# A graph network's edge pass: exact tiles of 128 edges, summed transposed at a loaded node offset

**Trace summary.** How to read it: one execution, slowest core, us unless ns; L and a number is a source line. 1 busy time by engine, 2 the same in 40 slices (tenths; PEclk the granted TensorE clock), 3 DMA queues, 4 the chain that set the end, 5 groups by cost and what they waited for, 6 DMA issues and landing times. The chain is left out here.

```text
span 2555.1 us, 60334 instructions
## 1 busy us (share of the span) xinstructions
PE 1990.4 (78%) x17839; PEld 1664.5 (65%) x17839; DVE 1796.6 (70%) x5072; ACT 1481.0 (58%) x4592; POOL 1760.9 (69%) x1699
## 2 busy tenths in 40 slices
PE   4678788787887877778788788787887878876777
PEld 2557666676666766667666666665666766765777
DVE  6578687787777767768777687776777777766322
ACT  3556566575666656657666576665665666654000
POOL 1577777777777777777777777777777777773001
PEclk8899989999999998999989999899999999988988
DMA  5443433434334343343343433434334343344956
GB/s 157 138 149 100 137 108 99 147 99 129 117 98 149 97 133 112 97 147 99 111 135 98 148 98 114 132 97 146 99 97 148 97 125 120 98 159 155 408 211 278
DMA packets 164595, 343.70 MB, mean 135 GB/s; under 512 B 100089, under 2 KB 113796, under 8 KB 157997
## 3 DMA queue, kind: packets, MB, share of 16 engines
q1 hardware_dynamic: 108490, 228.72, 25.0%
q0 software_dynamic: 54304, 112.49, 16.7%
q10 hardware_dynamic: 1616, 0.62, 0.1%
HBM read 293.52 MB, written 48.95 MB: 134 GB/s over the span
## 5 line engine op out<-in xcount | busy, mean ns | idle before, releaser
L912 POOL DMA_INDIRECT work<-y_table,rows x1666 | 1737.3, 1043 | 519.5 <-issue 507.4
L1101 PE MATMUL bank<-cell_hot,low_hot 128*128 128x400 bf16 (+1 forms) x3920 | 828.5, 345 | 290.0 <-DVE low_hot L962 284.1
L959 DVE TENSOR_SCALAR cell_hot<-cell_key,cell_of 128x784 bf16<-128x784 f16 x1960 | 795.2, 429 | 0.0
L1101 PEld LDWEIGHTS bank<-cell_hot,low_hot 128*128 128x128 bf16 x3920 | 380.3, 101 | 508.8 <-ACT over_junk L1038 168.1
L1021 ACT ACTIVATE msgs<-msgs 128x512 f32<-128x512 f32 (+1 forms) x441 | 268.3, 608 | 643.6 <-DVE msgs L972 630.3
L972 DVE TENSOR_TENSOR msgs<-bank,work 128x512 f32<-128x512 f32 (+1 forms) x441 | 289.2, 656 | 461.1 <-DMA work<-y_table,rows 457.3
L1069 PE MATMUL bank<-msgs,hot 128*128 128x129 f32 x3332 | 468.7, 283 | 146.7 <-DVE agg L698 118.2
L1069 PEld LDWEIGHTS bank<-msgs,hot 128*128 128x128 f32 x3332 | 438.4, 197 | 196.9 <-ACT msgs L1021 170.0
L1081 PEld LDWEIGHTS bank<-wm_bot,edges_T 128*128 128x128 f32 x3332 | 471.7, 207 | 50.0 <-issue 11.1
L1081 PE MATMUL bank<-wm_bot,edges_T 128*128 128x128 f32 x3332 | 486.8, 292 | 9.8 <-ACT edges_T L1007 9.1
L1038 ACT ACTIVATE over_junk<-bank,neg_exact 128x400 bf16<-128x400 f32 (+1 forms) x784 | 461.3, 588 | 0.0
(11 more groups left out here) (144 smaller groups left out, 980.2 us busy)
## 6 DMA issues: line engine op xcount, KB each, us to landing
work<-in_edge_attr SPq DMA_DIRECT2D x49, 2176.0 KB
work<-adjacency SPq DMA_DIRECT2D x14, 3136.0 KB, 13.3
adjacency<-cells SPq DMA_DIRECT2D x49, 784.0 KB
work<-y_table,rows POOLq DMA_INDIRECT x1666, 2.6
agg<-adjacency SPq DMA_DIRECT2D x5, 3136.0 KB, 12.2
keys<-fields SPq DMA_DIRECT2D x392, 7.5 KB
y_table<-agg SPq DMA_DIRECT2D x7, 448.0 KB, 3.0
out_nodes<-cell_hot POOLq DMA_DIRECT2D x12, 256.0 KB, 6.7
```

The source lines that it names most:

```text
L912: pool.indirect_dma_start(gathered[:, q, t, :], None, y_table[:, :], bass.IndirectOffsetOnAxis(ap=rows[:, q, 0, t:t + 1], axis=0))\
L959: dve.tensor_scalar(cell_hot[:, n % 2, t, :], cell_key[:, :], cell_of[:, q, n, t:t + 1], None, ALU.is_equal)
L1101: last = pe.matmul(cell_bank[h][:, 0:hi - lo], low_hot[:, w % 2, t, :], cell_hot[:, w % 2, t, lo:hi], start=t == 0, stop=t == WK - 1)
```

**Timings so far.**

| quantity | before |
|---|---|
| time, median of 3 runs | 2563.99 us (2563.24 to 2566.2) |
| profiled execution, its own span | 2555.1 us |
| PE busy | 1990.4 us (78%) |
| VectorE (DVE) busy | 1796.6 us (70%) |
| GpSimd (POOL) busy | 1760.9 us (69%) |
| ScalarE (ACT) busy | 1481.0 us (58%) |

**Computes.**

```python
h = relu(layernorm(x))
# layer 0
msg = relu(concat([h[src], edge_attr]) @ W_msg + b_msg)
mean = segment_sum(msg, dst) / max(count(dst), 1)[:, None]
u = layernorm(concat([h, mean]) @ W_upd + b_upd) * gamma + beta
x = x + relu(u + h)
# layer 1, with a self loop on every node
h = relu(layernorm(x))
def conv(h, W, b):
    z = (h @ W) * dinv[:, None]
    return (segment_sum(z[src], dst) + z) * dinv[:, None] + b   # dinv = 1 / sqrt(count + 1)
out = x + conv(relu(conv(h, W1, b1)), W2, b2)
```

**Patch.** The host now lays the inputs out: `src` and `dst` by tiles of 128 edges, 32 tiles an iteration (49 iterations, 27 tiles in the last), the edge features transposed, and the first node of each 1024 edges. Tiles no longer overlap, so the edges of an iteration aren't those of one node tile. The transposes on PE and their copies on ScalarE are gone. A scatter now gives features x 48 nodes, summed in PSUM over two groups (1024 edges), and VectorE adds it into `aggT` at a node offset that it loads into a register. The adjacency is made in windows of 8 nodes (16 an iteration, two in each of eight groups), with three one-hots of 392 and three of 128 for each; the one-hot of the low part is made by three `tensor_scalar` in place of one `tensor_tensor`. Cells are copied by pairs of windows. The count of a node tile's edges is taken from its cells by 49 matmuls of one column, the update follows two iterations behind, the first stage is reordered, and the tests for the exact path stand at the end.

```diff
 @block.gpsimd
-    at_least(pool, added, k * NG - NG)
-    for n, (j, c) in enumerate(GROUPS):
-        for t in range(j, j + c):
+    for n, c in enumerate(groups_of(k)):
+        if not is_first(k, 1):
+            pool.wait_ge(added, k * NG - NG + (n + 1))
+        for t in range(c):
             pool.indirect_dma_start(...)
 @block.vector
+    def one_hots(k, q, w):
+        at_least(dve, half_done, k * WINDOWS + (w - 1))
+        for t in range(WK):                       # WK = 3
+            dve.tensor_scalar(cell_hot[:, w % 2, t, :], cell_key[:, :], cell_of[:, q, w, t:t + 1], None,
+                              ALU.is_equal)
+        for t in range(WK):
+            last = dve.tensor_scalar(low_hot[:, w % 2, t, :], iota_b[:, :], keys[:, q, w, t, 2:3], None,
+                                     ALU.is_equal)
+        last.then_inc(cell_hots, 1)
+    def add_sums(k, s):
+        dve.wait_ge(scattered, min((s + 1) * SG, sum(c > 0 for c in groups_of(k))) + k * NG)
+        first = dve.value_load(firsts_i[0:1, bass.ds(k, 1), s:s + 1]...)
+        to = aggT[:, bass.ds(first, SPAN)]        # SPAN = 48
+        dve.tensor_tensor(to, to, acc[:, 0:SPAN], ALU.add).then_inc(sum_added, 1)
     def emit(k, q, i):
         for n, c in enumerate(groups):
             at_least(dve, scattered, k * NG + (n - 1))
-            dve.tensor_tensor(hot[:, b, 0:c, :], over(iota[:, :], c), wide(dst_loc..., P), ALU.is_equal)
+            dve.tensor_tensor(hot[:, b, 0:c, :], over(iota[:, 0:SPAN], c), wide(dst_loc..., SPAN), ALU.is_equal)
-            for t in range(WK):                   # WK = 5, windows of 16 nodes
-                dve.tensor_scalar(cell_hot[:, n % 2, t, :], cell_key[:, :], cell_of[:, q, n, t:t + 1], ...)
-                between(k, q, i, more, n, t)
-            dve.tensor_tensor(low_hot[:, n % 2, :, :], ...).then_inc(cell_hots, 1)
+            one_hots(k, q, 2 * n)
+            degree(k, n)
+            update(k, n)
+            ...
             dve.wait_ge(products, k * NG + (n + 1))
-            dve.wait_ge(group_in[q][n], i * 16 * c + 16 * c)
+            dve.wait_ge(group_in[n], k * (16 * GT) + 16 * c)
             dve.tensor_tensor(msgs..., pm[b]..., gathered..., ALU.add).then_inc(added, 1)
+            one_hots(k, q, 2 * n + 1)
 @block.tensor
     def scatter(...):
         for t in range(c):
-            last = pe.matmul(acc[:, 0:D + 1], hot[:, 1 - b, t, :], msgs[:, 1 - b, t, :], ...)
+            last = pe.matmul(acc[:, 0:SPAN], msgs[:, b, t, :], hot[:, b, t, :], ...)
     def emit(...):
         for n, ... in enumerate(groups):
-            if 1 <= n <= WINDOWS:
-                half(k, n - 1, 0)
-            pe.wait_ge(copied, k * NG + (n + 1))
+            half(k, 2 * n)                        # waits for cell_hots of window 2n
             at_least(pe, added, k * NG + (n - 1))
             for t in range(c):
-                last = pe.matmul(pm[b]..., edges_T[:, b, t * P:t * P + P], wm_bot[:, :], ...)
+                last = pe.matmul(pm[b]..., edge_in[:, at:at + P], wm_bot[:, :], ...)
             last.then_inc(products, 1)
-            transpose_group(k, q, i, n + 1)
-            if 1 <= n <= WINDOWS:
-                half(k, n - 1, 1)
-            scatter(k, b, n)                      # scatters group n - 1
-            update_pe(pe, k, n)
+            half(k, 2 * n + 1)
+            scatter(k, n - 1)
+            degree(k, q, n)                       # 49 matmuls of one column, in group 1
+            update(k, n)
```

More of the change, by code:

```diff
@@ L39, in gnn_kernel @@
     TAIL = N - FULL * P
[L40 to L47, removed]
+    NG = TILES // GT
+    NS = NG // SG
+    LAST = -(-E // P) - (NT - 1) * TILES
+    LAST_GROUPS = [min(GT, LAST - g) for g in range(0, LAST, GT)]
+    LG = len(LAST_GROUPS)
+    BT = 7
     NB = NT // BT
-    assert NT % BT == 0 and NT % 2 == 1 and NB >= 5
-    SUB = 16
+    SUB = 8
     WINDOWS = P // SUB
+    PAIRS = WINDOWS // 2
     WK = -(-(SUB * E // N) // P) + 1
@@ L136, in gnn_kernel @@
[L136 to L143, removed]
@@ L154, in wide @@
+        cell_banks = [ctx.enter_context(nc.psum_tensor(f"cell_banks{i}", [P, 2, 512], F32)) for i in range(2)]
+        single = [ctx.enter_context(nc.psum_tensor(f"bank{i}", [P, 512], F32)) for i in range(4)]
+        bank = [*single, *(b[:, i, :] for b in cell_banks for i in range(2))]
+        pm, acc, upd = bank[0:2], bank[2], bank[3]
         def wide(ap, n=D):
@@ L184, in is_first @@
             return isinstance(k, int) and k < n
[L186 to L199, removed]
@@ new lines, in gnn_kernel @@
+        s_x = [sem(f"x{b}_loaded") for b in range(NB)]
+        y_stored = [sem(f"y_stored{u}") for u in range(3)]
+        y_turn, y_acc = [(0, 1), (6, 7)], [(2, 3), (4, 5)]
+        field_f = work[0:SP_, 0:FIELDS * PER].rearrange("p (k c) -> p k c", c=FIELDS)
+        dst_i = cells[0:SP_, :, :, :, :].rearrange("p q a w d -> p (q a w d)").bitcast(I32)[:, 0:PER]
+        assert FIELDS * PER <= TILES * P + 2 * GT * D
+        y_rows = [work[:, TILES * P + 2 * GT * D + u * BT * D:TILES * P + 2 * GT * D + (u + 1) * BT * D]
+                  .rearrange("p (t f) -> p t f", f=D) for u in range(3)]
@@ L231, in gnn_kernel @@
[L231 to L236, removed]
+        window_no = over_junk[0:SP_, :, :].rearrange("p q c -> p (q c)").bitcast(F16)[:, 0:NW]
@@ L238, in gnn_kernel @@
+        assert SAMPLES % SB == 0 and 2 * SB * NW <= 2 * NT * PARTS * HID and NW <= 2 * CELLS and NW <= NT * HID
         with nc.Block() as block:
@@ new lines, in _ @@
+                for b in range(NB):
+                    dve.wait_ge(s_x[b], 16 if b < NB - 1 else 32)
+                    if b == 0:
+                        dve.wait_ge(s_w, 16 * 12)
+                    for t in range(BT):
+                        last = dve.bn_stats(stats[:, b % 2, t, :], column_of(x_sb, b * BT + t))
+                    last.then_inc(y_stats, 1)
+                    dve.wait_ge(y_stats, b + 1)
+                    if b >= 2:
+                        dve.wait_ge(h_ready, b - 1)
+                    for t in range(BT):
+                        last = dve.bn_aggr(moments[:, b % 2, t, :], stats[:, b % 2, t, :])
+                    last.then_inc(y_moments, 1)
+                    if b >= 1:
+                        scale(b - 1)
+                    if b >= 3:
+                        add_row(b - 3)
+                    if b == 2:
+                        dve.wait_ge(s_src, 16)
+                        dve.tensor_scalar(field_f[:, :, 2].bitcast(I32), src_i[:, :], P - 1, None, ALU.bitwise_and)\
+                           .then_inc(s_low, 1)
+                        dve.wait_ge(s_low, 1)
+                        dve.tensor_scalar(src_i[:, :], src_i[:, :], 7, None, ALU.logical_shift_right).then_inc(s_high, 1)
+                        dve.wait_ge(s_high, 1)
+                        dve.tensor_scalar(field_f[:, :, 1], src_i[:, :], float(SUB), 1.0, ALU.mult, ALU.add)\
+                           .then_inc(s_f, 1)
@@ L441, in _, with turn @@
+                dve.wait_ge(s_startf, 2)
+                dve.tensor_scalar(window_starts[:, :], starts_f[:, :], 0.0, float(E - WEDGES), ALU.max, ALU.min)\
+                   .then_inc(s_start, 1)
+                dve.wait_ge(s_wb, 1)
+                dve.wait_ge(s_start, 1)
             @block.tensor
             def _(pe):
+                def turn(b):
+                    pe.wait_ge(h_ready, b + 1)
+                    if b >= 2:
+                        pe.wait_ge(y_copied, b - 1)
+                    for t, place in enumerate(halves(*y_turn[b % 2], BT)):
+                        last = pe.transpose(place, column_of(h_sb, b * BT + t), ident[:, :])
+                    last.then_inc(y_transposed, 1)
@@ new lines, in multiply @@
+                def multiply(b):
+                    pe.wait_ge(y_copied, b + 1)
+                    if b >= 2:
+                        pe.wait_ge(y_added, b - 1)
+                    for t, place in enumerate(halves(*y_acc[b % 2], BT)):
+                        last = pe.matmul(place, hT[:, b * BT + t, :], wm_top[:, :], start=True, stop=True)
+                    last.then_inc(y_products, 1)
+                pe.wait_ge(s_w, 16 * 12)
+                pe.wait_ge(s_pc, 3)
+                for b in range(NB):
+                    if b >= 1:
+                        turn(b - 1)
+                    if b >= 2:
+                        multiply(b - 2)
@@ L443, in _ @@
+                turn(NB - 1)
+                multiply(NB - 2)
+                multiply(NB - 1)
+                pe.wait_ge(y_copied, NB)
                 pe.wait_ge(s_vc, 3)
@@ L446, in _ @@
                     for j in range(SB):
-                        last = pe.matmul(bank[4][0:1, 0:NW], ones_b, less[:, n % 2, j, :],
-                                         start=n + j == 0, stop=n * SB + j == SAMPLES - 1)
+                        for half in range(2):
+                            last = pe.matmul(bank[half][0:1, 0:CELLS], ones_b[0:SP_, :],
```

(223 more changed lines are left out.)

1297 lines of the change are left out of this document (536 added, 761 removed).

**Estimate beforehand.** The prediction took serial hand-offs between VectorE and PE to bound the loop: 49 chunks of 56.5 us, 2768 us, with about 310 us outside the loop, gave 3075 us, range 2770 to 3330.

**Effect.** The edit cost 50.1% of the run time.

| quantity | after |
|---|---|
| time, median of 4 runs | 3855.22 us (3838.65 to 3858.05) |
| ratio to before | 1.501 (95% interval 1.498 to 1.504) |
| profiled execution, its own span | 3856.0 us |
| PE / VectorE / GpSimd / ScalarE busy | 62% / 45% / 39% / 28% |

Every engine's share of busy time fell. The loss lies in the loop: over 1000 to 2000 us GpSimd started 741 gathers before and 444 after, so a chunk of 34 took 1000 x 34 / 741 = 45.9 us and an iteration of 32 takes 1000 x 32 / 444 = 72.1 us. Times 49 that is 1284 us more, of 1291 us in all.

What follows compares the result with a forecast made beforehand.

Steps and rivals of the forecast that it cites:

- both waits would become serial: In each group, VectorE waits for PE's products and then for its scatter, one after the other: 6.6 us a group.
- VectorE's share of a group: Loop, one group of four tiles: two windows' one-hots, hot and the add on VectorE, 3.34 us.
- PE's share of a group: Loop, one group of four tiles: two windows' cell matmuls, the products and the scatter on PE, 3.24 us.
- The same sum: Loop, one group: VectorE's 3.34 us plus PE's 3.24 us, 6.6 us, or 53 us for eight groups.
- the node update's chain: Loop, groups 3 and 4: the longer chain of the node update adds 3 to 4 us a chunk.
- about 310 us lie outside the loop: Outside the loop: 310 us remain, about unchanged, as the node norm's earlier start pays for later sampling.
- The rival: Loop: hand-offs overlap, so 1563 gathers of 1.353 us bind, 2425 us with 310 outside; chance of faster 0.17.

Runs made afterwards that it cites:

- fillers: Two f32 matmuls on constants added ahead of each window's cells, against the kernel with products and scatter ahead of the cells: 2748.77 us.

**Why the prediction was right in its direction and 780 us short.**

- **The main cause, as measured.** In each group of four edge tiles VectorE and PE now take turns twice: VectorE's one-hots, then PE's cells and products, VectorE's add and next one-hots, then PE's cells and scatter. In one group of the profile PE is busy for 5.60 us and VectorE for 3.53, and the group takes 9.21 us. With PE told to make products and scatter ahead of the cells, and nothing else changed but one wait, the kernel took 2710 us for 3855: the order of PE's queue accounts for 1145 of the 1291 us that the change lost. About half of that is PE's clock, which the idle time brings down: useless matmuls that raise the clock gave 586 us back with the order left as it was, and from there the better order is worth another 560 (3270 to 2710 us). The split is an estimate, since those matmuls take time themselves.
- **That both waits would become serial: right.** The prediction named both hand-offs, and taking one away at a time gave 3190 us (products ahead of the first window's cells) and 3107 us (scatter ahead of the second's).
- **VectorE's share of a group: right.** 3.34 us were put in, 3.53 were measured, a short add of the summed messages (0.19 us) among them that the forecast left out.
- **The step that failed: PE's share of a group, put at 3.24 us.** This term was mis-sized. It was summed from rows of the kernel before, in whose loop PE was busy for 80% of the time and ran at a granted clock of 0.93. The same sum said that PE would stand idle for 3.34 of every 6.6 us, and the clock was not asked again. It fell to 0.58 over the loop (0.50 in the group that was measured, the lower of the two levels), and PE's share was 5.60 us: three cell matmuls 1.16 us in place of 0.61 (twice in a group), the eight f32 passes of the products, two for each tile, 1.92 in place of 1.05, those of the scatter 1.78 in place of 0.97. That group took 9.2 us for the 6.6 forecast, an iteration of eight groups 72.1 for 56.5, and 49 x 15.6 = 764 us is nearly the whole miss of 780.
- **The run that shows it.** With the order left as changed and five useless f32 matmuls ahead of each window's cells, PE's clock was granted at 0.95 and the kernel took 3270 us, 586 us less with more work. A group without the update's chain then took 6.67 us, almost the 6.6 forecast: the sum was right for a clock that stays up, and the clock was what it lacked. An iteration took 1000 x 32 / 532 = 60.2 us (532 gathers in 1000 us) for the 56.5 forecast.
- **That the node update's chain adds 3 to 4 us an iteration, in groups 3 and 4: wrong for the changed kernel, right for a clock that stays up.** Over 30 iterations of the changed kernel these two groups took 18.2 us together and the other six 8.9 us each, so the chain added 0.4 us and lay inside waits that were there anyway. In the run with the clock held up it added 3.1 us.
- **That about 310 us lie outside the loop: near.** 3855 - 49 x 72.1 is 322 us.
- **The rival, hand-offs that overlap so that GpSimd's row gathers set the pace at 2425 us: fell.** The gathers stood idle for VectorE's add in 468 of 1000 us. Even with products and scatter both ahead of the cells, at 2710 us, they did so for 196 us.
- **What stays open.** The kernel with both hand-offs taken apart is still 146 us over the kernel before (an iteration takes 48.9 us for 45.9). In 1000 us of its trace VectorE waits at least 65 us for ScalarE inside the node update, and PE 81 us for the sum that VectorE reads from one PSUM bank; no run took either away. How much its clock of 0.74 costs is open as well: fillers raised it to 0.85 and the kernel got 39 us slower, but they cost time themselves.

**What to carry to other kernels.**

When a change reorders queues, write the chain of one step engine by engine and look for a result that an engine hands over and needs back within the same step; one step of lag between the two can be worth more than the instructions that a change saves (here order alone was worth 1145 us). Then ask what PE's idle time in the new chain does to its clock before using durations from a trace in which PE was busy. And keep the lag where it costs nothing: moving the cells a whole group later gave 2993 us, with waits in its trace for the update that stands behind them, while moving products and scatter ahead of them gave 2710.

**What the runs showed of the hardware.**

More work on PE made a kernel faster: 3920 f32 matmuls without use took 586 us off it, at a clock of 0.95 for 0.58. In an order in which PE idles less, 1568 of them raised the clock from 0.74 to 0.85 and cost 39 us.

A gather got shorter, from 1048 ns in the mean to 945, with 128 rows each in both. In the kernel before, on VectorE and GpSimd:

```profile
1036.81 0.79 DVE L962 TENSOR_TENSOR low_hot<-iota_b,src_low 128x640 bf16<-128x640 bf16 x1
1036.93 1.49 POOL L912 DMA_INDIRECT work<-y_table,rows  x1 [0.30 <-issue]
```

This gather took 1.49 us and ended 0.82 us after the `tensor_tensor` beside it. Another, of 1.90 us, ended 0.83 us after its own. Over the loop the 541 gathers that overlap such a `tensor_tensor` took 1.17 us in the mean, the others 0.98, but 205 of the 541 stayed below 1 us. In the changed kernel `low_hot` is made by `tensor_scalar`, and gathers that run beside it take 0.94 us:

```profile
1503.47 0.57 DVE L622 TENSOR_SCALAR low_hot<-iota_b,keys 128x128 bf16<-128x128 bf16 x3
1503.64 0.94 POOL L566 DMA_INDIRECT work<-y_table,src_rows  x1 [3.29 <-DVE msgs L737]
```

The Trainium skill, "SBUF — State Buffer", section "Who interferes with whom", says that a VectorE instruction with two SBUF inputs contends with a GpSimd instruction that reads SBUF. The rows agree in part: this `tensor_tensor` reads `iota_b` and `src_low`, the gather reads `rows`, and gathers beside it are longer in the mean, though not each of them. That it is the cause was not tried by a run. It did not matter for the time, since the gathers no longer set the pace.
